# Cross attention with its scores made key by query, the softmax taken over partitions and the division moved to the end

## The chip, the cores and the metric

The kernel runs on one core of one Trainium2 chip. The metric is the device time of one execution in microseconds (us). TensorE (PE) does the matrix products, VectorE (DVE), ScalarE (ACT) and GpSimd (POOL) work element by element, and SyncE (SP) issues most transfers. Each engine executes its own instructions in program order and waits for the others on semaphores.

## The reference

The model is a chain of layers over a state of 8 x 64 rows of 512. The change touches only the cross attention of the first layer, over a context of 8 batches x 1601 rows of 512 (8 key and value heads, 4 query heads for each of them, head size 128):

```python
q = (query @ Wq + bq).reshape(B, L, NKV, G, HDIM)
k_, v_ = jnp.split(kv @ Wkv + bkv, 2, axis=-1)
...
scores = jnp.einsum('blkgd,bmkd->bkglm', q, k) * scale
attn = jax.nn.softmax(scores, axis=-1)
o = jnp.einsum('bkglm,bmkd->blkgd', attn, v).reshape(B, L, NHEAD * HDIM)
return o @ Wo + bo
```

After it come a state-space layer, linear layers, a second context attention, a self attention and a feed-forward layer.

## The kernel before

Every matrix product in this part takes three matmuls (`product`, L51 to L55), since each operand is split into a rounded high half and a low half that holds the rest: hi x hi, hi x lo and lo x hi. So wherever a result of TensorE becomes an operand again, ScalarE writes the high half out of PSUM, VectorE writes the low half, and only then is the PSUM buffer free.

`cross_attention` (L99) works on 64 units: 8 batches b, and in each 8 heads j. One unit has 256 queries (4 query heads x 64 rows, two blocks u of 128) and 1601 keys. The keys stand in 4 tiles of 402 columns (`TILES`, NT = 4), and in 13 chunks of 128 rows that are taken two by two (NC = 13, 7 groups g, the last one a single chunk of 65 rows). For a unit TensorE makes:

- `key_tile`: the transposed keys, 4 tiles x 12 matmuls of 402 columns, through the two buffers of `kv_ps`;
- `value_tile`: the values of two heads at once, for even j only, 7 tiles of 24 matmuls of 256 columns (the last has 12), through the same two buffers;
- `score_tile`: queries on partitions, keys along the row, 2 x 4 tiles x 3 matmuls of 402 columns into `s_ps`. VectorE scales each tile into `prob` and takes its maximum in the same instruction (L491). ScalarE exponentiates a row of 1601 in place and sums it (L414). VectorE multiplies it by the reciprocal of the sum (L502, L504);
- `transposes`: 26 transposes of 128x128 of the normalised probabilities into `t_ps`. ScalarE makes the high half (L435), VectorE the low half (L512), in two slots;
- `pv`: 39 matmuls of 256 columns that multiply the values with the transposed probabilities. ScalarE adds the value bias (L440) and SP stores the result to `o_scratch`.

The order is written out by hand, in the same way for each engine. `group(b, j)` on TensorE interleaves the score tiles of unit j with transposes and `pv` of unit j-1. Then `project` makes the values of j (for even j) and the keys of j+1. So scores, transposes and products of neighbouring units cover each other, and the softmax of unit j runs on ScalarE and VectorE under the projections.

The context of a batch (`ctx_hi`, `ctx_lo`) is split out of `ctx_raw`, which holds all four tiles. SP loads the tiles of the next batch at j = 2. At the end of a batch GpSimd makes four high halves as soon as the last key tiles have been read (L249) and three low halves (L254). VectorE makes the low half of the first tile (L464) between its other instructions. GpSimd also splits the weights and the queries of every unit (L238, L240). For the first batch `queries` (L660) loads and splits the context while the query projection runs.

## Time and profile before

| what | value |
|---|---|
| median of 3 runs | 3098.0 us (3091.99 to 3099.3) |
| the profiled execution, its time | 3095.47 us |
| the profiled execution, its span | 3093.2 us |
| PE, DVE, ACT, POOL busy | 90%, 58%, 39%, 30% of the span |
| cross attention | from 119 us to 2107 us of the span |

The span reaches from the first to the last instruction of the profiled execution; its time also holds the 2.3 us around it. Busy time of PE counts matmuls whose ends overlap the next ones, so for a stream of matmuls the distance from start to start is what one costs. One cycle over all queues of the cross attention is a pair of units, an even and an odd one.

### The profile page before, as it was taken

The numbers are of one execution on the slowest core, as the hardware profiler recorded it, in microseconds if no ns is written. First come the engines' busy times: TensorE is split into PE (matmuls) and PEld (weight loads), VectorE is DVE, ScalarE is ACT, GpSimd is POOL, SyncE is SP. The second block draws the span as 40 slices with busy tenths as digits, with TensorE's granted clock in tenths as the row PEclk, the third lists the DMA queues.
The fourth block names the chain that finished last, engine by engine and source line by source line (L and its number), as shares of the span: only waits on it lengthen the run. The fifth ranks groups of instructions, "written<-read, shape, count | busy, mean of one in ns | idle before, by whom it ended". The sixth has DMA issues, their size and how long they took to land. (4 is left out here: it accounts for less than half of the span.)

```text
span 3093.2 us, 49507 instructions
## 1 busy us (share of the span) xinstructions
PE 2791.6 (90%) x17552; PEld 2517.5 (81%) x17552; DVE 1781.5 (58%) x3298; ACT 1195.9 (39%) x2198; POOL 935.1 (30%) x683
## 2 busy tenths in 40 slices
PE   8899999999999999999999999997865667996878
PEld 6799999999999999999999999996751225774666
DVE  2255545554555455555554555454558997786773
ACT  3234333443334334433433334333343433442542
POOL 3111311412311231131131131200007751585652
PEclk9999999999999999999999999998978988997878
DMA  6210020020011002101012001004230002442100
GB/s 220 84 64 28 29 71 22 28 74 26 21 50 52 26 22 71 35 22 65 28 29 71 22 28 34 22 10 174 89 132 28 0 0 87 141 151 72 46 1 14
DMA packets 92419, 169.18 MB, mean 55 GB/s; under 512 B 8434, under 2 KB 57842, under 8 KB 89098
## 3 DMA queue, kind: packets, MB, share of 16 engines
q1 hardware_dynamic: 81274, 153.54, 15.0%
q10 hardware_dynamic: 10896, 12.39, 1.2%
q8 instruction: 147, 2.41, 0.3%
q14 instruction: 102, 0.84, 0.1%
HBM read 145.92 MB, written 19.73 MB: 54 GB/s over the span
## 5 line engine op out<-in xcount | busy, mean ns | idle before, releaser
L55 PE MATMUL xa_kv_ps<-xa_wv_hi,ctx_lo 128*128 128x256 f32 (+1 forms) x1664 | 469.4, 282 | 0.0
L53 PE MATMUL xa_kv_ps<-xa_wv_hi,ctx_hi 128*128 128x256 f32 (+1 forms) x1664 | 466.7, 280 | 0.0
L54 PE MATMUL xa_kv_ps<-xa_wv_lo,ctx_hi 128*128 128x256 f32 (+1 forms) x1664 | 464.6, 279 | 0.0
L435 ACT ACTIVATE xa_pt_hi<-xa_t_ps 128x512 fp32r<-128x512 f32 (+1 forms) x448 | 253.8, 567 | 422.4 <-PE xa_t_ps L351 422.2
L238 POOL TENSOR_SCALAR xa_wk_hi<-xa_wk_raw 128x512 fp32r<-128x512 f32 x64 | 39.8, 622 | 1169.9 <-DMA xa_wk_raw<-in_xa_wk 1122.2
L53 PE MATMUL xa_kv_ps<-ctx_hi,xa_wk_hi 128*128 128x402 f32 (+1 forms) x1024 | 360.7, 352 | 15.6 <-POOL xa_wk_lo L240 11.0
L512 DVE TENSOR_TENSOR xa_pt_lo<-xa_t_ps,xa_pt_hi 128x512 fp32r<-128x512 f32 (+1 forms) x448 | 291.9, 652 | 120.7 <-ACT xa_pt_hi L435 116.5
L55 PE MATMUL xa_kv_ps<-ctx_hi,xa_wk_lo 128*128 128x402 f32 (+1 forms) x1024 | 356.2, 348 | 0.0
L54 PE MATMUL xa_kv_ps<-ctx_lo,xa_wk_hi 128*128 128x402 f32 (+1 forms) x1024 | 355.5, 347 | 0.0
L491 DVE TENSOR_SCALAR_CACHE_REDUCE xa_prob<-xa_s_ps 128x402 f32<-128x402 f32 (+1 forms) x512 | 289.4, 566 | 99.4 <-PE xa_s_ps L55 99.4
L480 DVE TENSOR_TENSOR xa_v_lo<-xa_kv_ps,xa_v_hi 128x512 fp32r<-128x512 f32 (+1 forms) x224 | 146.3, 653 | 321.6 <-ACT xa_v_hi L408 318.7
L472 DVE SCALAR_TENSOR_TENSOR xa_k_lo<-xa_kv_ps,xa_bk_sb,xa_k_hi 128x402 fp32r<-128x402 f32 (+1 forms) x256 | 162.0, 633 | 258.2 <-ACT xa_k_hi L401 257.4
L54 PEld LDWEIGHTS xa_kv_ps<-xa_wv_lo,ctx_hi 128*128 128x128 f32 (+1 forms) x1664 | 307.9, 185 | 0.0
L55 PEld LDWEIGHTS xa_kv_ps<-xa_wv_hi,ctx_lo 128*128 128x128 f32 (+1 forms) x1664 | 306.0, 184 | 0.0
L53 PEld LDWEIGHTS xa_kv_ps<-xa_wv_hi,ctx_hi 128*128 128x128 f32 (+1 forms) x1664 | 305.6, 184 | 0.0
L401 ACT ACTIVATE xa_k_hi<-xa_kv_ps,xa_bk_sb 128x402 fp32r<-128x402 f32 (+1 forms) x256 | 152.8, 597 | 350.9 <-PE xa_kv_ps L55 350.0
L408 ACT ACTIVATE xa_v_hi<-xa_kv_ps 128x512 fp32r<-128x512 f32 (+1 forms) x224 | 127.1, 568 | 359.4 <-PE xa_kv_ps L55 359.4
L351 PE MATMUL xa_t_ps<-all_ident,xa_prob 128*128 128x128 f32 (+1 forms) x1664 | 256.0, 274 | 5.1 <-DVE xa_prob L504 5.1
L53 PE MATMUL xa_o_ps<-xa_pt_hi,xa_v_hi 128*128 128x256 f32 (+1 forms) x832 | 242.8, 292 | 11.2 <-DVE xa_pt_lo L512 11.0
L1230 PE MATMUL ms_y_ps<-mamba_a_h_c,all_ident 128*128 128x512 f32 x256 | 141.2, 681 | 104.7 <-DVE mamba_a_h_c L1215 104.6
L55 PE MATMUL xa_o_ps<-xa_pt_hi,xa_v_lo 128*128 128x256 f32 (+1 forms) x832 | 233.9, 281 | 0.0
L54 PE MATMUL xa_o_ps<-xa_pt_lo,xa_v_hi 128*128 128x256 f32 (+1 forms) x832 | 233.6, 281 | 0.0
(356 smaller groups left out, 6609.9 us busy)
## 6 DMA issues: line engine op xcount, KB each, us to landing
ca_nat<-in_ctx SPq DMA_DIRECT2D x48, 512.0 KB, 4.8
ctx_raw<-in_ctx_t SPq DMA_DIRECT2D x24, 804.0 KB, 7.0
xa_wk_raw<-in_xa_wk SPq DMA_DIRECT2D x64, 256.0 KB, 2.8
xa_wv_raw<-in_xa_wv SPq DMA_DIRECT2D x32, 512.0 KB, 4.4
q_raw<-in_xa_wq SPq DMA_DIRECT2D x8, 1024.0 KB, 5.1
q_scratch<-q_q_sb ACTq DMA_DIRECT2D x8, 1024.0 KB, 4.4
xa_q_raw<-q_scratch SPq DMA_DIRECT2D x64, 128.0 KB, 2.5
o_scratch<-xa_o_sb SPq DMA_DIRECT2D x64, 128.0 KB, 1.8
```

The lines of the kernel that those rows point to most:

```text
L53: nc.tensor.matmul(out, left[0], right[0], start=first, stop=False)
L54: nc.tensor.matmul(out, left[0], right[1], start=False, stop=False)
L55: return nc.tensor.matmul(out, left[1], right[0], start=False, stop=last)
L351: end = nc.tensor.transpose(t_ps[0:r, n % 2, o:o + P], prob[:, j % 2, u, c * P:c * P + r], ident[:, :])
L401: nc.scalar.activation(k_hi[:, c:c + w], kv_ps[:, n % 2, 0:w], ACT.Identity, bias=bk_sb[:, j % NKV:j % NKV + 1]).then_inc(kv_hi, 1)
L408: nc.scalar.activation(v_hi[0:r, 2 * g:2 * g + m, :], kv_ps[0:r, n % 2, 0:m * 2 * D].rearrange("p (c d) -> p c d", c=m), ACT.Copy).then_in ...
L435: nc.scalar.activation(pt_hi[0:r, n % NPT, 0:m, :], t_ps[0:r, n % 2, 0:m * NQ].rearrange("p (c d) -> p c d", c=m), ACT.Copy).then_inc(t_hi, 1)
L472: nc.vector.scalar_tensor_tensor(out=k_lo[:, c:c + w], in0=kv_ps[:, n % 2, 0:w], scalar=bk_sb[:, j % NKV:j % NKV + 1], in1=k_hi[:, c:c + w ...
L480: nc.vector.tensor_tensor(v_lo[0:r, 2 * g:2 * g + m, :], kv_ps[0:r, n % 2, 0:m * 2 * D].rearrange("p (c d) -> p c d", c=m), v_hi[0:r, 2 * ...
L491: nc.vector.tensor_scalar(prob[:, j % 2, u, c:c + w], s_ps[:, n % 2, 0:w], SCALE, None, ALU.mult, ALU.max, accum_out=tmax[:, u, t:t + 1]). ...
L512: nc.vector.tensor_tensor(pt_lo[0:r, n % NPT, 0:m, :], t_ps[0:r, n % 2, 0:m * NQ].rearrange("p (c d) -> p c d", c=m), pt_hi[0:r, n % NPT, ...
L1230: end = nc.tensor.matmul(y_ps[:, c % 2, :], ident[:, :], by_state(h_c, i % HC)[:, n, :], start=h == 0 and n == 0, stop=h == NH - 1 and n = ...
```

## The change

The scores are made with keys on partitions and queries along the row (`scores`), so that the exponentials stand at once in the layout that the product with the values needs, and the 26 transposes are gone. The maximum and the sum over the keys now go over partitions and chunks:

- ScalarE copies the scores out of PSUM into `st` (two buffers of 13 x 256) in 7 copies. VectorE reduces the chunks to one maximum for each partition and query (`maxima`: two reductions of 6 chunks, which read `st` with the chunks innermost, 1 KB apart, and two maxima of 256 columns).
- TensorE turns the 128 x 256 partial maxima (two transposes), VectorE reduces them and negates (`negated`), ScalarE scales two identities with the result (`diagonal`), and TensorE multiplies them with ones (`spread_maxima`), which puts the negated maximum of each query on all partitions of `bm_ps`.
- VectorE adds it to the scores (`shifted`), ScalarE exponentiates (`exponential`) and makes the high half (`high`), GpSimd the low half (`low`), each in four pieces of 4, 4, 4 and 1 chunks. `pt_hi` and `pt_lo` hold a whole unit, once.
- VectorE sums the chunks of the exponentials (`summed`, again chunks innermost). TensorE adds up over partitions with a matmul with ones in full float32 at the end of `attend`, and `normalise` on VectorE takes the reciprocal of 128 x 256 sums and multiplies the 128 x 256 outputs by it. ScalarE adds the bias.

The order of all queues is new, with one pattern for even and one for odd j. Weights are loaded and split two units ahead. The last reader of the old context is `value_tile` of j = 6, before the scores of j = 7. `ctx_raw` holds two tiles instead of four: the tiles 2 and 3 of the next batch are loaded when GpSimd has finished the tiles 0 and 1, and GpSimd makes all low halves. In `queries` the tiles 2 and 3 are loaded behind the loop over the query weights.

```diff
-        self.raw = scope.sb("raw", [P, KC, self.SE])
+        self.raw = scope.sb("raw", [P, 2, KC, self.TILES[0][1]])
...
                 if j == 2 and not last:
-                    sp.wait_ge(ctx_lo_dve, b * LO_DVE + LO_DVE)
-                    sp.wait_ge(ctx_lo_pool, b * (NT - LO_DVE) + NT - LO_DVE)
-                    context.load(sp, b + 1)
+                    for t in range(2):
+                        sp.wait_ge(ctx_lo_set, b * NT + NT - 1 + t)
+                        context.load(sp, b + 1, t)
                 store(b, j - 1)
+                if j == NKV - 2 and not last:
+                    for t in range(2, NT):
+                        sp.wait_ge(ctx_lo_set, b * NT + NT + t - 1)
+                        context.load(sp, b + 1, t)
...
+            def key_weights(b, j, first=False):
+                pool.wait_ge(wk_in[j % 2], (b * (NKV // 2) + j // 2 + 1) * 16)
+                if not first:
+                    pool.wait_ge(kv_full, b * KV_TILES + key_at(j - 2) + NT)
+                halves(wk_hi[:, j % 2], wk_lo[:, j % 2], wk_raw[:, j % 2], count(b, j, 0)).then_inc(wk_split, 1)
+                pool.wait_ge(q_in[j % 2], (b * (NKV // 2) + j // 2 + 1) * 16)
+                if not first:
+                    pool.wait_ge(s_full, unit(b, j - 1) * NG)
...
             def split_ctx(b, n):
                 for t, (c, w) in enumerate(TILES):
                     pool.wait_ge(ctx_in[t], (n + 1) * 16)
-                    pool.wait_ge(kv_full, kv_done(b, kv_tile(NKV - 1) + t + 1))
+                    used = min(NG, -(-(c + w) // (2 * P)))
+                    pool.wait_ge(kv_full, b * KV_TILES + value_at(NKV - 2) + used)
                     apart(pool, passed)
+                    raw, hi, lo = context.parts(t)
+                    nc.gpsimd.tensor_scalar(hi, raw, 1.0, 1.0, ALU.mult, ALU.mult).then_inc(ctx_hi_set, 1)
+                    pool.wait_ge(ctx_hi_set, n * NT + t + 1)
+                    nc.gpsimd.tensor_tensor(lo, raw, hi.bitcast(F32), ALU.subtract).then_inc(ctx_lo_set, 1)
+            def low(b, j):
+                for p, (a, z) in enumerate(PIECES):
+                    r = rows(z - 1)
+                    pool.wait_ge(hi_set, unit(b, j) * NP + p + 1)
+                    nc.gpsimd.tensor_tensor(pt_lo[0:r, a:z, :], st[0:r, j % 2, a:z, :], pt_hi[0:r, a:z, :].bitcast(F32),
+                                            ALU.subtract).then_inc(lo_set, 1)
...
             def group(b, j, last):
-                weights(b, j)
-                if j == NKV:
+                if not last or j + 2 < NKV:
+                    key_weights(b, j + 2)
+                low(b, j)
+                if j == NKV - 2 and not last:
                     split_ctx(b, b + 1)
+                if j % 2 == 0 and (not last or j + 2 < NKV):
+                    value_weights(b, j + 2)
...
+            def scores(b, j):
+                pe.wait_ge(q_split, unit(b, j) + 1)
+                seen = -1
+                for g in range(NG):
+                    n = j * NG + g
+                    pe.wait_ge(s_free, b * (NKV * NG) + n + 1)
+                    for c in range(2 * g, min(2 * g + 2, NC)):
+                        r = rows(c)
+                        t = (c * P + r - 1) // TILES[0][1]
+                        if t > seen:
+                            pe.wait_ge(kv_free, b * KV_TILES + key_at(j) + t + 3)
+                            seen = t
+                        s = slice(c * P, c * P + r)
+                        o = (c % 2) * NQ
+                        end = product(nc, s_ps[0:r, n % 2, o:o + NQ], (k_hi[:, s], k_lo[:, s]),
+                                      (q_hi[:, j % 2], q_lo[:, j % 2]), True, True)
+                    end.then_inc(s_full, 1)
+            def turn_maxima(b, j):
+                pe.wait_ge(mx_set, unit(b, j) + 1)
+                for u in range(NU):
+                    end = nc.tensor.transpose(mt_ps[:, u * P:(u + 1) * P], mx[:, 0, u * P:(u + 1) * P], ident[:, :])
+                end.then_inc(mt_full, 1)
+            def spread_maxima(b, j):
+                pe.wait_ge(diag_set, unit(b, j) + 1)
+                nc.tensor.matmul(bm_ps[:, 0:NQ], ones_r[:, :], diag[:, :], start=True, stop=True).then_inc(bm_full, 1)
+            def attend(b, j):
+                pe.wait_ge(on_set, unit(b, j) + 1)
+                pe.wait_ge(kv_free, b * KV_TILES + value_at(j) + NG + 2)
+                d = slice((j % 2) * D, (j % 2 + 1) * D)
+                for p, (a, z) in enumerate(PIECES):
+                    pe.wait_ge(lo_set, unit(b, j) * NP + p + 1)
+                    for c in range(a, z):
+                        r = rows(c)
+                        product(nc, o_ps[:, j % 2, 0:NQ], (v_hi[0:r, c, d], v_lo[0:r, c, d]),
+                                (pt_hi[0:r, c], pt_lo[0:r, c]), c == 0, c == NC - 1)
+                pe.wait_ge(sum_set, unit(b, j) + 1)
+                nc.tensor.matmul(o_ps[:, j % 2, NQ:2 * NQ], ones[:, :], sums[:, 2, :], start=True, stop=True
+                                 ).then_inc(o_full, 1)
...
+            def group(b, j, last, alone=False):
+                scores(b, j)
+                keys = list(range(NT)) if has_keys(j, last) else []
+                if j % 2:
+                    attend(b, j - 1)
+                else:
+                    for _ in range(2):
+                        key_tile(b, j + 1, keys.pop(0))
+                turn_maxima(b, j)
+                if keys:
+                    key_tile(b, j + 1, keys.pop(0))
+                spread_maxima(b, j)
+                for t in keys:
+                    key_tile(b, j + 1, t)
+                if j % 2 == 0:
+                    if not alone:
+                        attend(b, j - 1)
+                    for g in range(NG):
+                        value_tile(b, j, g)
...
+            def copies(b, j):
                 for g in range(NG):
+                    act.wait_ge(s_full, b * (NKV * NG) + n + 1)
+                    nc.scalar.activation(st[0:r, j % 2, 2 * g:2 * g + m, :],
+                                         s_ps[0:r, n % 2, 0:m * NQ].rearrange("p (c q) -> p c q", c=m),
+                                         ACT.Copy).then_inc(s_free, 1)
+            def diagonal(b, j):
+                act.wait_ge(nmx_set, unit(b, j) + 1)
+                for u in range(NU):
+                    end = nc.scalar.activation(diag[:, u * P:(u + 1) * P], ident[:, :], ACT.Copy, scale=nmx[:, u:u + 1])
+                end.then_inc(diag_set, 1)
+            def exponential(b, j, p):
+                a, z = PIECES[p]
+                t = st[0:rows(z - 1), j % 2, a:z, :]
+                act.wait_ge(sub_set, unit(b, j) * NP + p + 1)
+                nc.scalar.activation(t, t, ACT.Exp, scale=SCALE).then_inc(exp_set, 1)
+            def high(b, j, p):
+                a, z = PIECES[p]
+                r = rows(z - 1)
+                act.wait_ge(exp_set, unit(b, j) * NP + p + 1)
+                act.wait_ge(o_full, unit(b, j) + 1)
+                nc.scalar.activation(pt_hi[0:r, a:z, :], st[0:r, j % 2, a:z, :], ACT.Copy).then_inc(hi_set, 1)
+            def with_bias(b, j):
+                act.wait_ge(on_set, unit(b, j) + 3)
+                nc.scalar.activation(o_sb[:, j % 2], o_sb[:, j % 2], ACT.Identity,
                                      bias=bv_sb[:, j:j + 1]).then_inc(o_free, 1)
...
+            def group(b, j, last, alone=False):
+                copies(b, j)
+                if j % 2 == 0:
+                    if not alone:
+                        high(b, j - 1, 2)
+                        high(b, j - 1, 3)
+                    key_tile(b, j + 1, 0)
+                    key_tile(b, j + 1, 1)
+                    diagonal(b, j)
+                    exponential(b, j, 0)
+                    key_tile(b, j + 1, 2)
+                    exponential(b, j, 1)
+                    key_tile(b, j + 1, 3)
+                    exponential(b, j, 2)
+                    exponential(b, j, 3)
+                    high(b, j, 0)
+                    high(b, j, 1)
+                    value_tile(b, j, 0)
+                    high(b, j, 2)
+                    if not alone:
+                        with_bias(b, j - 1)
+                    high(b, j, 3)
+                    for g in range(1, NG):
+                        value_tile(b, j, g)
+                else:
+                    keys = has_keys(j, last)
+                    diagonal(b, j)
+                    if keys:
+                        key_tile(b, j + 1, 0)
+                    with_bias(b, j - 1)
+                    exponential(b, j, 0)
+                    if keys:
+                        key_tile(b, j + 1, 1)
+                    exponential(b, j, 1)
+                    exponential(b, j, 2)
+                    if keys:
+                        key_tile(b, j + 1, 2)
+                    exponential(b, j, 3)
+                    high(b, j, 0)
+                    if keys:
+                        key_tile(b, j + 1, 3)
+                    high(b, j, 1)
...
+            def by_query(j, a, z):
+                return st[:, j % 2, a:z, :].rearrange("p c q -> p q c")
+            def maxima(b, j):
+                n = unit(b, j)
+                for h in range(2):
+                    dve.wait_ge(s_free, n * NG + (h + 1) * HALF // 2 + 2)
+                    nc.vector.tensor_reduce(mx[:, h, :], by_query(j, h * HALF, (h + 1) * HALF), AX_X,
+                                            ALU.max).then_inc(mx_step, 1)
+                dve.wait_ge(mx_step, n * 3 + 2)
+                nc.vector.tensor_tensor(mx[:, 0, :], mx[:, 0, :], mx[:, 1, :], ALU.max).then_inc(mx_step, 1)
+                r = rows(NC - 1)
+                dve.wait_ge(mx_step, n * 3 + 3)
+                dve.wait_ge(s_free, n * NG + NG + 2)
+                nc.vector.tensor_tensor(mx[0:r, 0, :], mx[0:r, 0, :], st[0:r, j % 2, NC - 1, :], ALU.max).then_inc(mx_set, 1)
+            def negated(b, j):
+                dve.wait_ge(mt_full, unit(b, j) + 1)
+                nc.vector.tensor_reduce(nmx[:, :], mt_ps[:, 0:NQ].rearrange("p (u k) -> p u k", u=NU), AX_X, ALU.max,
+                                        negate=True).then_inc(nmx_set, 1)
+            def shifted(b, j, p):
+                a, z = PIECES[p]
+                r = rows(z - 1)
+                t = st[0:r, j % 2, a:z, :]
+                dve.wait_ge(bm_full, unit(b, j) + 1)
+                nc.vector.tensor_tensor(t, t, bm_ps[0:r, 0:NQ].unsqueeze(1).broadcast_to([r, z - a, NQ]),
+                                        ALU.add).then_inc(sub_set, 1)
+            def summed(b, j, h):
+                n = unit(b, j)
+                a, z = PIECES[2 * h][0], PIECES[2 * h + 1][1]
+                dve.wait_ge(exp_set, n * NP + 2 * h + 2)
+                nc.vector.tensor_reduce(sums[:, h, :], by_query(j, a, z), AX_X, ALU.add).then_inc(sum_part, 1)
+                if h == 1:
+                    dve.wait_ge(sum_part, n * 2 + 2)
+                    nc.vector.tensor_tensor(sums[:, 2, :], sums[:, 0, :], sums[:, 1, :], ALU.add).then_inc(sum_set, 1)
+            def normalise(b, j):
+                n = unit(b, j)
+                dve.wait_ge(o_full, n + 2)
+                nc.vector.reciprocal(rden[:, :], o_ps[:, j % 2, NQ:2 * NQ]).then_inc(rden_set, 1)
+                dve.wait_ge(rden_set, n + 1)
+                dve.wait_ge(o_out[j % 2], (b * (NKV // 2) + j // 2 + 1) * 16)
+                nc.vector.tensor_tensor(o_sb[:, j % 2], o_ps[:, j % 2, 0:NQ], rden[:, :], ALU.mult).then_inc(on_set, 1)
...
+            def group(b, j, last, alone=False):
+                maxima(b, j)
+                if j % 2 == 0:
+                    key_tile(b, j + 1, 0)
+                    key_tile(b, j + 1, 1)
+                    negated(b, j)
+                    shifted(b, j, 0)
+                    key_tile(b, j + 1, 2)
+                    shifted(b, j, 1)
+                    key_tile(b, j + 1, 3)
+                    shifted(b, j, 2)
+                    shifted(b, j, 3)
+                    summed(b, j, 0)
+                    if not alone:
+                        normalise(b, j - 1)
+                    summed(b, j, 1)
+                    for g in range(NG):
+                        value_tile(b, j, g)
+                else:
+                    keys = has_keys(j, last)
+                    negated(b, j)
+                    normalise(b, j - 1)
+                    shifted(b, j, 0)
+                    if keys:
+                        key_tile(b, j + 1, 0)
+                    shifted(b, j, 1)
+                    if keys:
+                        key_tile(b, j + 1, 1)
+                    shifted(b, j, 2)
+                    shifted(b, j, 3)
+                    if keys:
+                        key_tile(b, j + 1, 2)
+                    summed(b, j, 0)
+                    if keys:
+                        key_tile(b, j + 1, 3)
+                    summed(b, j, 1)
+            drive(dve, first, group, lambda b: normalise(b, NKV - 1))
...
-            context.load(sp, 0)
+            for t in range(2):
+                context.load(sp, 0, t)
             with sp.Fori(0, NKV // 2 - 1) as h:
                 for i in range(2):
                     sp.wait_ge(w_lo_set, 2 * h + i + 1)
                     sp.dma_start(raw[:, i], wq[2 * h + 2 + i]).then_inc(w_in[i], 16)
+            for t in range(2, len(context.TILES)):
+                sp.wait_ge(context.lo_set, t - 1)
+                context.load(sp, 0, t)
```

## Rows read from the trace of the kernel before

**Rows 1.** Windows: us, busy us of PE, PEld, DVE, ACT, POOL, PE clock, DMA share, GB/s.

```profile
177.00:2106.90 1929.90, 1894.41 (x13395) 1854.06 (x13393) 1039.82 (x2302) 753.95 (x1222) 435.96 (x353) 0.99 0.12 38
...
854.30:867.10 12.80, 12.41 (x63) 12.28 (x64) 5.81 (x12) 6.65 (x10) 3.02 (x4) 0.87 0.14 42
```

**Rows 2.** Timeline of ScalarE, its instruction that ends a unit (start us, us).

```profile
607.58 0.47 ACT L440 ACTIVATE xa_o_sb<-xa_o_ps,xa_bv_sb 128x256 f32<-128x256 f32 x1 [2.77 <-PE xa_o_ps L55]
...
751.34 0.47 ACT L440 ACTIVATE xa_o_sb<-xa_o_ps,xa_bv_sb 128x256 f32<-128x256 f32 x1 [1.24 <-PE xa_o_ps L55]
...
811.56 0.47 ACT L440 ACTIVATE xa_o_sb<-xa_o_ps,xa_bv_sb 128x256 f32<-128x256 f32 x1 [1.24 <-PE xa_o_ps L55]
...
854.27 0.47 ACT L440 ACTIVATE xa_o_sb<-xa_o_ps,xa_bv_sb 128x256 f32<-128x256 f32 x1 [2.77 <-PE xa_o_ps L55]
...
1102.75 0.47 ACT L440 ACTIVATE xa_o_sb<-xa_o_ps,xa_bv_sb 128x256 f32<-128x256 f32 x1 [2.78 <-PE xa_o_ps L55]
```

**Rows 3.** Timeline of TensorE inside a group, and of its float32 matmuls elsewhere.

```profile
802.76 0.60 PE L351 MATMUL xa_t_ps<-all_ident,xa_prob 128*128 128x128 f32 x4
803.11 0.43 PE L53 MATMUL xa_s_ps<-xa_k_hi,xa_q_hi 128*128 128x396 f32 x1
...
803.75 0.28 PE L53 MATMUL xa_o_ps<-xa_pt_hi,xa_v_hi 128*128 128x256 f32 x1
803.87 0.28 PE L54 MATMUL xa_o_ps<-xa_pt_lo,xa_v_hi 128*128 128x256 f32 x1
...
2445.05 1.98 PE L1230 MATMUL ms_y_ps<-mamba_a_h_c,all_ident 128*128 128x512 f32 x4 [1.33 <-DVE mamba_a_h_c L1215]
```

**Rows 4.** Timeline of ScalarE under the projections.

```profile
814.40 0.60 ACT L408 ACTIVATE xa_v_hi<-xa_kv_ps 128x512 fp32r<-128x512 f32 x1 [0.75 <-PE xa_kv_ps L55]
...
817.24 0.60 ACT L408 ACTIVATE xa_v_hi<-xa_kv_ps 128x512 fp32r<-128x512 f32 x1 [0.63 <-PE xa_kv_ps L55]
...
832.48 0.60 ACT L401 ACTIVATE xa_k_hi<-xa_kv_ps,xa_bk_sb 128x402 fp32r<-128x402 f32 x1 [2.10 <-PE xa_kv_ps L55]
834.68 0.60 ACT L401 ACTIVATE xa_k_hi<-xa_kv_ps,xa_bk_sb 128x402 fp32r<-128x402 f32 x1 [1.60 <-PE xa_kv_ps L55]
```

**Rows 5.** Groups by shape, ScalarE and VectorE (count, busy us, mean ns, idle before).

```profile
L936 ACT ACTIVATE mp_w_hi<-mp_raw 128x1024 fp32r<-128x1024 f32 x7 | 7.3, 1048 | 1.5 <-PEq L29 1.5
...
L480 DVE TENSOR_TENSOR xa_v_lo<-xa_kv_ps,xa_v_hi 128x512 fp32r<-128x512 f32 x192 | 132.9, 692 | 305.9 <-ACT xa_v_hi L408 303.0
L472 DVE SCALAR_TENSOR_TENSOR xa_k_lo<-xa_kv_ps,xa_bk_sb,xa_k_hi 128x402 fp32r<-128x402 f32 x192 | 121.9, 635 | 256.7 <-ACT xa_k_hi L401 255.9
L1215 DVE TENSOR_TENSOR mamba_a_h_c<-ms_h_ps,mamba_a_c_all 128x1024 f32<-128x1024 f32 x64 | 77.3, 1208 | 0.0
...
L2269 DVE TENSOR_REDUCE sa_nmx<-sa_s_sb 128x8 f32<-128x512 f32 x16 | 11.0, 686 | 0.5
```

**Rows 6.** Groups by shape, reciprocals and the scan on VectorE.

```profile
L1203 DVE TENSOR_TENSOR_SCAN ms_h_ps<-ms_h_ps,mamba_a_d_bu 128x1024 f32<-128x1024 f32 x64 | 146.2, 2285 | 1.5 <-ACT ms_h_ps L1154 1.5
...
L502 DVE RECIPROCAL xa_rden<-xa_den 128x1 f32<-128x1 f32 x128 | 20.3, 158 | 139.0 <-ACT xa_prob L414 139.0
...
L1055 DVE RECIPROCAL mr_ms<-mr_ms 128x12 f32<-128x12 f32 x1 | 0.2, 228 | 0.4 <-ACT mr_ms L1090 0.4
```

**Rows 7.** Groups by shape, GpSimd.

```profile
L240 POOL TENSOR_TENSOR xa_wv_lo<-xa_wv_raw,xa_wv_hi 128x1024 fp32r<-128x1024 f32 x32 | 76.8, 2399 | 2.7
...
L254 POOL TENSOR_TENSOR ctx_lo<-ctx_raw,ctx_hi 128x1608 fp32r<-128x1608 f32 x14 | 53.3, 3836 | 0.0
...
L249 POOL TENSOR_SCALAR ctx_hi<-ctx_raw 128x1608 fp32r<-128x1608 f32 x21 | 32.0, 1538 | 2.4 <-PE xa_kv_ps L55 2.4
```

**Rows 8.** One line's instructions on VectorE (duration ns min/median/max): L464, then L512.

```profile
L464 DVE TENSOR_TENSOR ctx_lo<-ctx_raw,ctx_hi x28: 568/1712/2416, 349.0 to 1844.3; 128x402 fp32r<-128x402 f32 x28
...
L512 DVE TENSOR_TENSOR xa_pt_lo<-xa_t_ps,xa_pt_hi x448: 410/692/694, 166.5 to 2105.2; 128x512 fp32r<-128x512 f32 x128, 65x256 fp32r<-65x256 f32 x22
```

**Rows 9.** DMA issues: count, KB each, median us to landing.

```profile
ctx_raw<-in_ctx_t SPq DMA_DIRECT2D x24, 804.0 KB, 7.0
```

373 lines of the change are left out of this document (108 added, 265 removed).

## The prediction

> **What bounds the kernel now.** The windows view shows the cross attention first: from 177 to 2107 us TensorE is busy 1894 of 1930 us at a clock of 0.99 of full speed, VectorE 1040, ScalarE 754, GpSimd 436 [rows 1]. So time is gained there only by fewer TensorE instructions, or lost by new waits of TensorE. The timeline of the instruction that ends a unit gives the cycle: a pair of units takes 811.56 - 751.34 = 60.2 us [rows 2]. TensorE's own steps add up to the same: a value tile every 2.84 us and a key tile every 2.20 us [rows 4], a score tile 0.64 us, four transposes 0.35 us, a 256-column matmul every 0.12 us [rows 3]. For a pair that is values 6.5 x 2.84 = 18.5, keys 8 x 2.20 = 17.6, scores 16 x 0.64 = 10.2, transposes 52 x 0.088 = 4.6 and products with the values 78 x 0.118 = 9.2, together 60.1 us. In a plain pair TensorE does not wait at all. The change of a batch costs extra: from 607.58 to 854.27 is 246.7 us, from 854.27 to 1102.75 is 248.5, against 4 x 60.2 = 240.9 [rows 2], so 5.8 or 7.6 us, the latter where the clock fell to 0.87 over 13 us [rows 1]. Seven such changes cost some 45 us.
>
> **TensorE's instructions after it.** Per pair the 52 transposes go (-4.6). The scores become 78 matmuls of 256 columns, 9.2 instead of 10.2 (-1.0). Added are 4 transposes and 2 matmuls with ones in the rounded format, 0.35 + 0.3 with their changes of format, and 2 float32 matmuls of 256 columns. Four of those with 512 columns take 1.98 us, of which the last one's latency is about 0.6, so one costs 0.46 us and half as many columns 0.25, taken as 0.35 with the change of format [rows 3]. Sum 55.9 us, 4.3 less than now. The whole question is what the waits put back, so I lay out one pair, from the durations in the rows. A step begins when its engine is free and its input has come, 0.05 us later.
>
> **Durations.** ScalarE: 0.60 for a copy out of PSUM [rows 4], 1.05 for a piece of 1024, 0.4 for one of 256. VectorE: low halves 0.69 (values) and 0.64 (keys), 1.21 for `shifted` of 1024, about 0.42 for 256; a reduction of 512 contiguous elements takes 0.686, which with its fixed 0.15 is one element a cycle, so 1.75 for 1536, 2.29 for 2048 and 1.5 for 1280 [rows 5]. No row reads elements 1 KB apart as `maxima` and `summed` do. The lower bound is that contiguous rate; the upper bound is the nearest VectorE row with two cycles for an element, the scan with 2285 ns for 1024 [rows 6], that is 3.35, 4.4 and 2.8 us. I take the lower, because it is the row of the same instruction. The reciprocal takes 158 ns (or a little less) for 1 element and 228 for 12, 6.4 to 7.6 ns an element [rows 6], so 1.8 to 2.1 us for the new 256; I take 2.1. GpSimd: 2.4 for a low half of 1024, 0.8 for 256 [rows 7].
>
> **Even unit** (t = 0: TensorE begins its scores). Scores end at 4.6, two key tiles at 9.0. The maxima: first reduction from the third copy at 2.95, second from the sixth at 5.1 to 6.85, two small maxima to 7.75, in time for the turn at 9.0. Key tile 2 runs to 11.5; the negated maximum (10.9) and the diagonals (11.4) are ready by then, the spread maximum stands at 11.8. Key tile 3, `attend` of j-1 and its matmul of sums run to 18.8, value tiles 0 and 1 to 24.5. Tile 2 needs the low half of tile 0, and this stands at the end of VectorE's list: shift 0 (to 13.1), low half of key 2, which waits while ScalarE makes exponential 0 ahead of the high half (to 15.3), shift 1 (16.4), low half of key 3, again behind an exponential (18.7), shifts 2 and 3 (20.1), first sum (22.2), reciprocal and product of j-1 (24.6), second sum (26.5), low half (27.1). TensorE stands idle from 24.5 to 27.1, **2.6 us**. The other five tiles end at 39.9. The high halves end on ScalarE at about 25 and GpSimd has the low halves by 31, hidden.
>
> **Odd unit** (from its scores). Scores to 4.6, `attend` of j-1 to 9.5, which hides the maxima; turn, key tile 0 to 12.0, spread maximum at 12.3. VectorE: negated, reciprocal and product (12.8), shift 0 (13.9), low half of key 0 (14.5, key tile 2 waits 0.15), and so on. Key tiles end at 18.9. The next scores fill two buffers by 20.3 and then need ScalarE, whose list before the copies still holds exponentials 2 and 3, high half 0, key 3 and high half 1: it comes to the first copy at 21.5, done at 22.1. Idle **1.85 us**. The next even unit so begins, as counted above, at 20.7. The pair takes 39.9 + 20.7 = **60.6 us**: 55.9 of work and 4.7 of waits.
>
> **What GpSimd takes from VectorE.** `ctx_lo` on VectorE, two inputs in SBUF, takes 0.57 us at best, 1.71 in the median and up to 2.42 beside GpSimd's own, while the low half with one input in PSUM never leaves 0.69 [rows 8]. The Trainium skill says the same (GPSIMD Engine Reference, Specifications: SBUF interfaces shared with VectorE for instructions with two SBUF inputs), and the trace agrees. The change adds GpSimd's 32 low pieces a batch of 8 and puts VectorE's small maxima and sums of two SBUF tiles among them. With the median's excess cut to 256 columns, 0.7 to 0.8 us each: the second sum's addition at t = 26 in the even unit lies under low piece 1 (24.9 to 27.3), +0.8 before value tile 2. In the odd unit the same addition runs to 25, so the next unit's first reduction starts 1.3 later than counted and its two small maxima fall under low piece 2; the turn then waits until 10.4 instead of 9.0, +1.4. Bounds: 0 (they fall into gaps) and 4 us (also the maxima of the odd unit). I take 2.2, a pair of **62.8 us**.
>
> **Batch changes.** The last reader of the old context is value tile 6 at t = 39.9 of j = 6. GpSimd is free after the low halves at 30.5 and needs 1.54 + 3.84 a tile [rows 7]: tile 0 at 35.9, tile 1 at 41.3. Tile 2 is loaded only from 35.9, landing 7.0 later [rows 9], done at 48.4, tile 3 at 53.9. TensorE wants them at 49.7, 51.9, 54.4 and 56.6. The low halves of VectorE (28 x 1.6 us) go away too. So I count the 45 us as gained, with 2.7 us of room. In `queries` the loads and splits of tiles 2 and 3 move behind the last query weights; I cost them at nothing, under the query projection, which lasts until shortly before the first key tile at 119 us. GpSimd needs 2 x 5.4 us for them, which is the price if that cover is gone. The start and the tail after the last unit come out equal within about 2 us.
>
> **Sum.** 32 pairs x (62.8 - 60.2) = +83, batches -45: +38 us on the profiled execution's 3095.5 (the median of the runs is 3098.0, 2.5 above it). Forecast 3134 us, slower by 1.2%. The change breaks even at a pair of 61.6 us. For pairs from 60.2 to 65.0 the time is 3050 to 3204.
>
> **Rivals.**
> - *The waits are not there* (25%). If VectorE's list before value tile 0's low half is 2.6 us shorter and ScalarE reaches the copies 1.9 us earlier, the pair is its work, 55.9 us: -138 - 45, 2912 us; with half of the waits left 2990. For it speaks that VectorE has over 5 us of slack elsewhere in the pair; against it that the chain in the even unit is twelve instructions in fixed order, ten of them with a row.
> - *Strided reductions cost two cycles an element* (20%). Then each unit has 1.6 x 2 + 2.1 + 1.3 = 6.6 us more on VectorE. By the same layout value tile 2 waits until t = 36, VectorE ends the odd unit 5 us later than TensorE's scores, and the turn waits 5 more: a pair of 71.7 us, +368 - 45, 3418 us. Nothing in the profile excludes it. The Trainium skill speaks for it (SBUF — State Buffer, section on Door 1, the DMA port swizzle: accesses that each go to a new 16-byte line pay a penalty, four float32 being the free stride); no row here shows it.
> - *The batch change becomes GpSimd's* (3%). Its room is 2.7 us after some 31 us of work in a row. If VectorE slows these instructions by a quarter, tile 3 comes 5 us late, seven times: +35, 3169 us.
> - *The clock* is inside the first case: gaps of 2.6 and 1.9 us within 60 are like those before the fall to 0.87 [rows 1], and one such fall a pair costs up to 1.7 us, which the upper end of 65 holds.
>
> **Chances and range.** The forecast case has 52%: of it 11 faster, 8 within 0.3%, 33 slower. With the rivals: faster by over 0.3% 0.36, within 0.3% (about what a measurement of this kernel can tell from no change) 0.08, slower 0.56. The cases lie on both sides, so the range must reach to both, 2920 to 3430 us; the forecast case alone has 3050 to 3204.
>
> **What would show it.** The profile after should have PE idle before `xa_kv_ps` released by DVE `xa_v_lo`, about 2.6 us 32 times, and before `xa_s_ps` released by ACT's copies, about 1.9 us; `TENSOR_REDUCE` of 1536 at 1.75 us (3.35 for the rival); `RECIPROCAL` of 256 near 2.1 us; a batch without the 5.8 us. The forecast is wrong above all if the reductions or the reciprocal have another rate, since each microsecond on VectorE's list in the even unit is 32 us of the total.

## The result and the profile after

The changed kernel takes 3457.6 us in the median of 4 runs, the kernel before 3096.4: a ratio of 1.117 (95% interval 1.115 to 1.119), slower by 361 us. I had forecast 3134 us, slower by 1.2%, and a range of 2920 to 3430. The direction was right, the size was not. The profiled execution takes 3461.05 us with a span of 3459.2. From the end of the cross attention to the end of the span both kernels take 984 to 987 us, so all of the loss lies in the cross attention.

The windows view of the changed kernel, first the cross attention, then one pair of units, answers to [rows 1]:

```profile
177.00:2475.80 2298.80, 1957.88 (x13084) 1880.86 (x13082) 1540.47 (x1351) 976.77 (x1601) 927.63 (x614) 0.92 0.10 32
890.90:962.60 71.70, 62.23 (x418) 59.86 (x418) 48.43 (x44) 31.08 (x52) 25.33 (x19) 0.93 0.08 23
```

TensorE now is idle for 9.5 us of a pair, and its clock, 0.99 before, is 0.92. The ScalarE instruction that ends a unit, in the timeline, gives the cycle, as in [rows 2]:

```profile
409.27 0.50 ACT L453 ACTIVATE xa_o_sb<-xa_o_sb,xa_bv_sb 128x256 f32<-128x256 f32 x1
...
702.60 0.50 ACT L453 ACTIVATE xa_o_sb<-xa_o_sb,xa_bv_sb 128x256 f32<-128x256 f32 x1
...
890.38 0.51 ACT L453 ACTIVATE xa_o_sb<-xa_o_sb,xa_bv_sb 128x256 f32<-128x256 f32 x1 [1.67 <-DVE xa_o_sb L576]
...
962.10 0.51 ACT L453 ACTIVATE xa_o_sb<-xa_o_sb,xa_bv_sb 128x256 f32<-128x256 f32 x1 [1.67 <-DVE xa_o_sb L576]
```

A pair takes 962.10 - 890.38 = 71.7 us, 11.5 more than before; 32 of them make 368 us. A batch takes 702.60 - 409.27 = 293.3 us, 6.5 more than four such pairs (counted from other units, a batch takes 291 to 296 us), so the change of batch costs about what it did.

What TensorE waits for in the cross attention (us in total, times, longest):

```profile
PE xa_kv_ps L53 <- DVE xa_v_lo L527: 164.6, 31, 5.4
PE xa_mt_ps L355 <- DVE xa_mx L546: 104.7, 38, 3.0
PE xa_s_ps L53 <- ACT xa_st L428: 45.8, 31, 1.5
```

These are the waits that the forecast named: before value tile 2 (2.6 us by the layout, 3.4 with GpSimd's share; found 5.3 us a pair), for ScalarE's copies (1.85, found 1.5), and for the turn of the maxima (the two transposes of the partial maxima) in the even unit (1.4, found 3.0). VectorE's groups by shape show why it is late:

```profile
L539 DVE TENSOR_REDUCE xa_mx<-xa_st 128x256 f32<-128x1536 f32 x128 | 369.4, 2927 | 87.6 <-ACT xa_st L428 87.6
L565 DVE TENSOR_REDUCE xa_sums<-xa_st 128x256 f32<-128x2048 f32 x64 | 249.3, 3896 | 0.0
L565 DVE TENSOR_REDUCE xa_sums<-xa_st 128x256 f32<-128x1280 f32 x64 | 154.8, 2419 | 0.0
L527 DVE TENSOR_TENSOR xa_v_lo<-xa_kv_ps,xa_v_hi 128x512 fp32r<-128x512 f32 x192 | 129.4, 687 | 375.1 <-ACT xa_v_hi L418 375.1
L573 DVE RECIPROCAL xa_rden<-xa_o_ps 128x256 f32<-128x256 f32 x64 | 111.7, 1746 | 5.4 <-PE xa_o_ps L373 5.4
```

The reductions take 2.93, 3.90 and 2.42 us where I had taken 1.75, 2.29 and 1.5; the reciprocal 1.75 where I had 2.1. The end of VectorE's list in an even unit stands in its timeline as it was laid out, only later:

```profile
884.23 3.99 DVE L565 TENSOR_REDUCE xa_sums<-xa_st 128x256 f32<-128x2048 f32 x1
888.14 1.74 DVE L573 RECIPROCAL xa_rden<-xa_o_ps 128x256 f32<-128x256 f32 x1
889.92 0.42 DVE L576 TENSOR_TENSOR xa_o_sb<-xa_o_ps,xa_rden 128x256 f32<-128x256 f32 x1
890.26 2.37 DVE L565 TENSOR_REDUCE xa_sums<-xa_st 128x256 f32<-128x1280 f32 x1
892.66 1.08 DVE L568 TENSOR_TENSOR xa_sums<-xa_sums 128x256 f32<-128x256 f32 x1
893.66 1.28 DVE L527 TENSOR_TENSOR xa_v_lo<-xa_kv_ps,xa_v_hi 128x512 fp32r<-128x512 f32 x2
```

TensorE resumes after 5.04 us:

```profile
894.39 0.58 PE L53 MATMUL xa_kv_ps<-xa_wv_hi,ctx_hi 128*128 128x256 f32 x1 [5.04 <-DVE xa_v_lo L527]
```

Its clock is then low, as short windows over the same pair show:

```profile
888.00:894.00 6.00, 1.35 (x12) 1.14 (x10) 5.93 (x6) 2.00 (x4) 6.00 (x4) 0.99 0.28 82
894.00:896.40 2.40, 2.01 (x9) 2.01 (x10) 0.93 (x2) 0.00 (x0) 0.32 (x1) 0.50 0.04 15
...
939.00:941.50 2.50, 0.60 (x4) 0.27 (x2) 2.50 (x1) 0.59 (x1) 2.42 (x4) 1.00 0.00 0
941.50:948.50 7.00, 5.94 (x19) 5.64 (x20) 3.03 (x7) 0.69 (x2) 1.51 (x3) 0.51 0.00 0
948.50:955.00 6.50, 6.50 (x50) 6.48 (x49) 3.28 (x5) 3.08 (x4) 0.00 (x0) 1.00 0.00 0
```

At 0.50 TensorE runs at 1.2 GHz instead of 2.4: in the timeline key tile 2, from its first matmul (943.11) to the one that spreads the maxima (947.29), takes 4.18 us instead of 2.3. Some 10 us of each pair pass at the lower level, part of them idle.

### The profile page after: what moved, and what is told of

It reads as the page before. It is cut to its first block and busy times, and to the rows that moved or that the text cites. A ratio compares the mean times of both kernels' runs of the same rounds, so it can differ in the third digit from the quotient of the medians.

```text
span 3459.2 us, 47676 instructions
## 1 busy us (share of the span) xinstructions
PE 2838.3 (82%) x17168; PEld 2529.2 (73%) x17168; DVE 2287.7 (66%) x2310; ACT 1421.5 (41%) x2582; POOL 1430.2 (41%) x949
## 5 line engine op out<-in xcount | busy, mean ns | idle before, releaser
L279 POOL TENSOR_TENSOR xa_pt_lo<-xa_st,xa_pt_hi 128x1024 fp32r<-128x1024 f32 (+1 forms) x256 | 503.1, 1993 | 976.2 <-ACT xa_pt_hi L449 976.2
L53 PE MATMUL xa_kv_ps<-xa_wv_hi,ctx_hi 128*128 128x256 f32 (+1 forms) x1664 | 509.0, 306 | 172.3 <-DVE xa_v_lo L527 170.6
L53 PEld LDWEIGHTS xa_kv_ps<-xa_wv_hi,ctx_hi 128*128 128x128 f32 (+1 forms) x1664 | 338.6, 203 | 180.4 <-DVE xa_v_lo L527 177.3
L539 DVE TENSOR_REDUCE xa_mx<-xa_st 128x256 f32<-128x1536 f32 x128 | 369.4, 2927 | 87.6 <-ACT xa_st L428 87.6
L565 DVE TENSOR_REDUCE xa_sums<-xa_st 128x256 f32<-128x2048 f32 (+1 forms) x128 | 404.0, 3157 | 0.0
L54 PEld LDWEIGHTS xa_kv_ps<-xa_wv_lo,ctx_hi 128*128 128x128 f32 (+1 forms) x1664 | 340.2, 204 | 0.8
L442 ACT ACTIVATE xa_st<-xa_st 128x1024 f32<-128x1024 f32 (+1 forms) x256 | 226.3, 896 | 277.9 <-DVE xa_st L558 274.1
L558 DVE TENSOR_TENSOR xa_st<-xa_st,xa_bm_ps 128x1024 f32<-128x1024 f32 (+1 forms) x256 | 253.6, 1012 | 107.5 <-PE xa_bm_ps L360 107.5
L53 PE MATMUL xa_s_ps<-xa_q_hi,xa_k_hi 128*128 128x256 f32 (+1 forms) x832 | 253.6, 305 | 57.1 <-ACT xa_st L428 45.8
L428 ACT ACTIVATE xa_st<-xa_s_ps 128x512 f32<-128x512 f32 (+1 forms) x448 | 246.4, 565 | 98.5 <-PE xa_s_ps L55 81.9
```

Of the source, the lines that this page charges most:

```text
L53: nc.tensor.matmul(out, left[0], right[0], start=first, stop=False)
L54: nc.tensor.matmul(out, left[0], right[1], start=False, stop=False)
L279: nc.gpsimd.tensor_tensor(pt_lo[0:r, a:z, :], st[0:r, j % 2, a:z, :], pt_hi[0:r, a:z, :].bitcast(F32), ALU.subtract).then_inc(lo_set, 1)
L428: nc.scalar.activation(st[0:r, j % 2, 2 * g:2 * g + m, :], s_ps[0:r, n % 2, 0:m * NQ].rearrange("p (c q) -> p c q", c=m), ACT.Copy).then_i ...
L442: nc.scalar.activation(t, t, ACT.Exp, scale=SCALE).then_inc(exp_set, 1)
L539: nc.vector.tensor_reduce(mx[:, h, :], by_query(j, h * HALF, (h + 1) * HALF), AX_X, ALU.max).then_inc(mx_step, 1)
```

## The experiments

All start from the changed kernel. Times are medians of 4 runs or more beside the kernel before, whose own median stayed between 3094.3 and 3097.2; `strides` is one run of 3439.0 us, used for its durations alone.

### Reductions that read neighbouring elements

```diff
-                    nc.vector.tensor_reduce(mx[:, h, :], by_query(j, h * HALF, (h + 1) * HALF), AX_X,
+                    nc.vector.tensor_reduce(mx[:, h, :], in_row(j, h * HALF, (h + 1) * HALF), AX_X,
...
+            def in_row(j, a, z):
+                return st[:, j % 2, a:z, :].rearrange("p c q -> p (c q)").rearrange("p (q c) -> p q c", c=z - a)
```

**contig_both** (maxima and sums):

> The four reductions of a unit read the same number of elements of the scores as after the change, but lying next to each other, so the maxima and sums are of other elements; all the rest stays. Theory (the distance of 1 KB between the elements of a reduction is what costs): 1536 elements take 1.75 us instead of 2.93, 2048 take 2.3 instead of 3.9, 1280 take 1.5 instead of 2.4, TensorE's wait before value tile 2 falls from 5.6 to 1 to 3 us a pair, the turn's wait from 3.0 to under 1.5; pair 61 to 65 us, 3110 to 3240 us in all. Rival (short groups of 5 to 8 elements for each output cost, whatever their distance): the durations stay at 2.9, 3.9 and 2.4 us and the time stays at 3457 us.

**contig_max** (maxima alone):

> Only the two reductions for the maxima read their elements next to each other (they are maxima of other elements). If distance is the cost: VectorE gets 2.4 us a unit back, the turn's wait of 3.0 us in the even unit goes nearly away, value tile 2 waits some 3 us instead of 5.6; pair 66 to 68 us, 3280 to 3340 us. If TensorE's waits do not come from the reductions: 3457 us.

**contig_sum** (sums alone):

> Only the two reductions for the sums read their elements next to each other (they are sums of other elements). If distance is the cost: VectorE gets 2.5 us a unit back, value tile 2 waits some 3 us instead of 5.6, and the turn of the even unit waits 0.5 to 1.5 us instead of 3.0, since VectorE ends the odd unit earlier; pair 65 to 68 us, 3250 to 3340 us. If distance costs nothing: 3457 us.

Measured: 3238.6, 3330.4 and 3351.1 us. Groups by shape of the first:

```profile
L542 DVE TENSOR_REDUCE xa_mx<-xa_st 128x256 f32<-128x1536 f32 x128 | 221.1, 1746 | 107.8 <-ACT xa_st L428 107.8
L568 DVE TENSOR_REDUCE xa_sums<-xa_st 128x256 f32<-128x2048 f32 x64 | 145.6, 2275 | 0.0
...
L568 DVE TENSOR_REDUCE xa_sums<-xa_st 128x256 f32<-128x1280 f32 x64 | 94.4, 1475 | 0.0
L571 DVE TENSOR_TENSOR xa_sums<-xa_sums 128x256 f32<-128x256 f32 x64 | 91.1, 1423 | 2.2
L545 DVE TENSOR_TENSOR xa_mx<-xa_mx 128x256 f32<-128x256 f32 x64 | 66.5, 1038 | 2.2
```

1746, 2275 and 1475 ns are the rates forecast from [rows 5]. So the distance of 1 KB makes an element cost 1.6 to 1.7 times as much, and short groups cost nothing. The rival fell. The distance is worth 219 us, 127 for the maxima alone and 107 for the sums alone. The sums alone gave less than the 117 us or more expected: the turn still waits up to 2.5 us there, not 0.5 to 1.5. This is the kernel that my sum described, and it still takes 105 us more than the 3134 forecast: pairs of 65.3 us, not 62.8.

### How far apart is free

```diff
+            def apart_by(j, a, z, k):
+                return st[:, j % 2, a:z, :].rearrange("p c q -> p (c q)").rearrange("p (a c k) -> p a k c", k=k, c=z - a)
```

**strides** (k = 2 and 4 for the maxima, 8 and 32 for the sums):

> Each of the four reductions of a unit reads the same number of elements, with the elements of one output 8 bytes apart (first maxima), 16 bytes (second maxima), 32 bytes (first sums, 2048 elements) and 128 bytes (second sums, 1280 elements); maxima and sums are of other elements. Theory of a free distance up to 16 bytes: the maxima take 1.75 us each, the sums 3.9 and 2.4 us as at 1 KB. Theory of any distance costing: all four as at 1 KB (2.9, 2.9, 3.9, 2.4). Theory of cost by large distance alone: 1.75, 1.75, 2.3 and 1.5 us.

Timeline of VectorE in a unit, first the maxima 8 bytes apart, then those 16 bytes apart; and its groups:

```profile
613.21 1.75 DVE L543 TENSOR_REDUCE xa_mx<-xa_st 128x256 f32<-128x1536 f32 x1 [2.18 <-ACT xa_st L428]
615.58 2.95 DVE L543 TENSOR_REDUCE xa_mx<-xa_st 128x256 f32<-128x1536 f32 x1 [0.62 <-ACT xa_st L428]
```

```profile
L571 DVE TENSOR_REDUCE xa_sums<-xa_st 128x256 f32<-128x2048 f32 x64 | 269.0, 4202 | 0.0
L571 DVE TENSOR_REDUCE xa_sums<-xa_st 128x256 f32<-128x1280 f32 x64 | 155.6, 2431 | 0.0
```

Eight bytes are free, 16 cost as much as 1 KB, and 32 a little more (4.20 against 3.90 us). None of my three theories fits: the free distance ends below 16 bytes. The Trainium skill (SBUF — State Buffer, section Door 1) puts the limit at 16-byte lines that want at least two hits each, and that half of its rule fits which of the four are slow, though not that 32 bytes cost more than 1 KB; its other half, that four float32 are the free stride, does not hold here.

### The same computation with pairs of chunks side by side

```diff
-        st = sc.sb("st", [P, 2, NC, NQ])
+        st = sc.sb("st", [P, 2, NG, NQ, 2])
...
+                return st[:, j % 2, a // 2:(z + 1) // 2].rearrange("p g q c -> p q g c")
```

**pairs:**

> The same computation as after the change, but the scores are stored with two neighbouring chunks of a query side by side (8 bytes), so that a reduction reads two elements next to each other and then goes on 2 KB away; ScalarE, VectorE and GpSimd read and write this layout elsewhere. Theory (what costs is one access for each 16-byte line; two in a line are free): the maxima take 1.75 us, the sums of 2048 2.3 us, the last sum now has 1536 elements and 1.75 us; if the other instructions keep their durations the time is that of the kernel with neighbouring elements, 3230 to 3260 us. Rivals: a jump of 2 KB costs even with two in a line (durations half way, 2.3 us and 3.1 us: 3350 us), or the layout slows the exponentials and high halves on ScalarE or the low pieces on GpSimd, which their rows will show.

Measured: 3294.5 us. Groups of VectorE, then of ScalarE:

```profile
L551 DVE TENSOR_REDUCE xa_mx<-xa_st 128x256 f32<-128x1536 f32 x128 | 223.4, 1749 | 124.4 <-ACT xa_st L440 124.4
L577 DVE TENSOR_REDUCE xa_sums<-xa_st 128x256 f32<-128x2048 f32 x64 | 145.7, 2276 | 0.0
```

```profile
L454 ACT ACTIVATE xa_st<-xa_st 128x1024 f32<-128x1024 f32 x192 | 221.7, 1155 | 229.9 <-DVE xa_st L570 228.9
L461 ACT ACTIVATE xa_pt_hi<-xa_st 128x1024 fp32r<-128x1024 f32 x192 | 214.1, 1132 | 0.0
```

Two neighbours and then a jump of 2 KB run at the full rate, as the two hits in a line would have it. Only 163 of the 219 us come back, and 3230 to 3260 us were expected. ScalarE takes 8 to 9% longer on this layout (1155 and 1132 ns against 1061 and 1047), which is the second rival, and the first fold of the maxima (VectorE's instruction that combines two partial results) now takes 1.32 us, against 1.04 with neighbouring elements. No run separates the two.

### The order of VectorE's list

```diff
                     summed(b, j, 0)
+                    value_tile(b, j, 0)
                     if not alone:
                         normalise(b, j - 1)
                     summed(b, j, 1)
-                    for g in range(NG):
+                    for g in range(1, NG):
```

**value_first:**

> The changed kernel with one line moved on VectorE: in the even unit the low half of value tile 0 stands right behind the first sum, ahead of reciprocal, product and second sum. Theory (the wait before value tile 2 is the end of VectorE's list): the low half comes 4.6 us or more earlier, the wait of 5.6 us a pair falls to 1 us or less, unless ScalarE's high half of value tile 0 is late, and value tile 3 waits for the low half of tile 1 up to 2.5 us instead; pair 68 to 70 us, 3340 to 3400 us. Rival (the time of VectorE in the whole pair decides): the turn of the maxima waits longer by what is gained here and the time stays within 10 us of 3457.

Measured: 3339.3 us, a pair of 68.4. Waits of TensorE:

```profile
PE xa_mt_ps L355 <- DVE xa_mx L546: 104.1, 38, 3.0
PE xa_kv_ps L53 <- DVE xa_v_lo L527: 75.7, 31, 2.5
```

One moved line is worth 118 us. The wait before value tile 2 has gone over to value tile 3 (2.5 us), and the turn waits as before, so the rival fell. So the place in the list weighs as much here as its length: the faster maxima alone gave 127 us, the faster sums alone 107.

### VectorE against GpSimd

```diff
-                nc.vector.tensor_tensor(mx[:, 0, :], mx[:, 0, :], mx[:, 1, :], ALU.max).then_inc(mx_step, 1)
+                nc.vector.tensor_tensor(mx[:, 0, :], mt_ps[:, 0:NQ], mx[:, 1, :], ALU.max).then_inc(mx_set, 1)
...
-                    nc.vector.tensor_tensor(sums[:, 2, :], sums[:, 0, :], sums[:, 1, :], ALU.add)
+                    nc.vector.tensor_tensor(sums[:, 2, :], mt_ps[:, 0:NQ], sums[:, 1, :], ALU.add)
```

**contig_port** (with neighbouring elements):

> The kernel with neighbouring elements in all four reductions (other elements are reduced), in which VectorE folds maxima and sums through a PSUM buffer, so that no instruction of its folds reads two inputs from SBUF. Theory (VectorE stands still for a whole GpSimd instruction when both want SBUF): the additions of 256 elements fall from 1.42 us to 0.42, the maxima from 1.04 and 0.64 to 0.42, the wait before value tile 2 from 3.1 to some 2 us, that of the turn from 0.6 to nothing: 3190 to 3210 us against 3239. Rival (the folds are slow for another reason, as their dependence on the instruction before): durations and time stay, 3239 us.

**port_only** (reductions as in the changed kernel):

> The changed kernel with nothing else changed than that VectorE folds its partial maxima and sums through PSUM, so that no fold reads two inputs from SBUF; the same computation. In the changed kernel the additions take 1.03 us in the median, the first maxima 0.43 us and up to 2.6, the second 0.42 or more. Theory (the slow reductions have moved the maxima out of GpSimd's way, so the conflict costs less here than in the kernel with neighbouring elements, where it was 97 us): 0.6 us a pair before value tile 2 and 0.3 to 0.5 at the turn, 2 us at each batch change, 3410 to 3430 us. Rival (same conflict as there): 3360 us.

Measured: 3142.4 us against 3238.6, and 3427.6 against 3457.6. Groups of the first:

```profile
L548 DVE TENSOR_TENSOR xa_mt_ps<-xa_mt_ps,xa_st 65x256 f32<-65x256 f32 x64 | 27.4, 429 | 7.2
L550 DVE TENSOR_TENSOR xa_mx<-xa_mt_ps,xa_mx 128x256 f32<-128x256 f32 x64 | 27.2, 425 | 2.2
...
L574 DVE TENSOR_TENSOR xa_sums<-xa_mt_ps,xa_sums 128x256 f32<-128x256 f32 x64 | 27.2, 425 | 2.2
```

With one input in PSUM the folds take 0.43 us, whatever GpSimd does; with two in SBUF up to 2.6. The gain of 96 us, 3.0 a pair, is two to three times what I expected of this run and more than the 2.2 in the forecast. The waits themselves shrank by 1.5 us a pair (before value tile 2 from 3.1 to 2.2, at the turn from 0.6 to nothing); with them went many of the clock's falls (mean clock 0.99 against 0.97 from 177 to 1900 us), and a pair without a fall takes 61.9 us, one with a fall 63.4. In the changed kernel the same conflict costs 30 us. At one of its batch changes a fold of 256 elements takes 2.49 us: it starts just behind a GpSimd instruction of 2.36 us and ends just after it:

```profile
694.67 2.36 POOL L241 TENSOR_TENSOR xa_wv_lo<-xa_wv_raw,xa_wv_hi 128x1024 fp32r<-128x1024 f32 x1
...
694.82 2.49 DVE L542 TENSOR_TENSOR xa_mx<-xa_mx 128x256 f32<-128x256 f32 x1
```

The Trainium skill (SBUF — State Buffer, section Who interferes with whom) calls the shared pair of ports an exclusive lock; the trace agrees.

### TensorE's clock

```diff
+                if g == 2:
+                    idle(64)
...
+            def idle(count):
+                for _ in range(count):
+                    nc.tensor.matmul(mt_ps[:, NQ:NQ + P], ones_r[:, :], ones_r[:, :], start=True, stop=True)
```

**warm:**

> The changed kernel plus 64 short matmuls of 128 columns on TensorE (into PSUM columns that nothing reads) ahead of value tile 2 and 32 ahead of the turn in the even unit, where TensorE stands idle for 5.6 and 3.0 us; at full clock they take some 3.8 and 1.9 us. Theory (TensorE's clock falls to 1.2 GHz after these idle stretches, 10.2 us of each pair, which costs 5 us of work a pair): the falls go away and the time falls by up to 32 x 5 = 160 us, to 3300 to 3340 us, though work is added and VectorE's list is as long as before. Rival (the falls do no harm, since VectorE sets the end anyway): 3457 us or more.

**warm2** (44 and 24 instead of 64 and 32):

> As the run with extra matmuls, but 44 before value tile 2 and 24 before the turn, which at the 0.108 us that one took there make 4.8 and 2.6 us and so end before VectorE does. Theory (the falls of the clock cost 4 us of TensorE's work a pair: key tile 2 4.18 us instead of 2.30, key tile 3 0.4, five value tiles 1.2, the rest 0.5): clock 0.99 to 1.00 through the cross attention, pair 67.7 us, 3310 to 3340 us. Rival (the first run had nearly all of the gain, the rest is VectorE's): 3380 to 3400 us.

Measured: 3398.8 and 3360.0 us, so adding work to TensorE makes the kernel up to 98 us faster, though both runs stayed above the time expected. In the first the clock stays at 1.00, but the 96 matmuls added to each pair take 0.11 us each, not 0.06, and outlast the idle stretches. In the second they fit, with waits of 0.6 and 0.4 us left behind them. Its windows around value tile 2 show that one of the two falls remains:

```profile
846.30:853.60 7.30, 7.30 (x64) 7.27 (x62) 7.27 (x5) 4.69 (x6) 3.80 (x2) 1.00 0.01 2
...
857.80:861.20 3.40, 3.36 (x16) 3.36 (x17) 0.58 (x1) 0.00 (x0) 0.00 (x0) 0.53 0.00 0
861.20:872.00 10.80, 10.80 (x93) 10.80 (x92) 2.42 (x4) 2.40 (x4) 0.00 (x0) 0.99 0.01 2
```

Before that fall TensorE was busy throughout, with value tiles and then the added matmuls, but for the last 0.65 us. A pair takes 68.6 us against 71.7, and the remaining fall costs 1.4 (tiles 2 to 6 in 14.4 us instead of 13.0). The saving of 3.1 and this 1.4 make 4 to 4.5 us a pair, an estimate of 130 to 145 us in all for what the falls cost the changed kernel.

### A third buffer for the scores

```diff
-        s_ps = sc.ps("s_ps", [P, 2, 512])
-        mt_ps, bm_ps = sc.ps("mt_ps", [P, 512]), sc.ps("bm_ps", [P, 512])
+        s_ps = sc.ps("s_ps", [P, 3, 512])
+        mt_ps = sc.ps("mt_ps", [P, 512])
```

**contig_port3:**

> The kernel with neighbouring elements in the reductions (other elements are reduced) and folds through PSUM, with a third buffer for the score tiles (the turned and the spread maxima share one PSUM bank for it). Theory (TensorE's scores take 5.3 us a unit instead of 4.6 because two buffers wait for ScalarE's copy at every second tile, and the wait of 1.5 us for the copies of the even unit is a matter of one buffer): scores 4.6 to 4.7 us, the wait 0.8 us, a pair 2.0 us shorter: 3070 to 3090 us against 3142. Rival (ScalarE's copies are the bound, not the number of buffers): the time stays within 15 us.

Measured: 3101.5 us against 3142.4, 41 us instead of the 52 to 72 expected. The wait for copies fell from 1.5 to 0.9 us, but this kernel's mean clock in the cross attention is 0.98 against 0.99: a fall comes with most pairs (61.6 us with one, 60.1 without).

### Everything together

```diff
                     if not alone:
                         normalise(b, j - 1)
                     value_tile(b, j, 0)
                     summed_part(b, j, 0)
                     value_tile(b, j, 1)
                     summed_part(b, j, 1)
```

**v1:**

> The whole computation, with the pair layout, one reduction of all 14 chunk places for the sums (3584 elements, 3.8 us, without an addition), the maxima folded through PSUM, VectorE's low half of value tile 0 ahead of the sum, ScalarE's high halves of value tiles 0 and 1 and of key tile 3 earlier and one high piece moved behind the next copies. Theory (waits and reductions are the whole loss): no wait before value tile 2, under 1 us before the copies and at the turn, the clock stays up; a pair of 58 to 60 us, 3020 to 3090 us. Rival (the clock falls anyway or VectorE's list stays the bound): pair over 62 us, over 3130 us.

**v2:**

> The whole computation: the kernel with pair layout, folds through PSUM and new order, with the third score buffer, and the sum of the even unit in two parts around the low half of value tile 1. Theory (the work of TensorE is all that is left): scores 4.7 us instead of 5.4, no wait before value tiles 2 and 3, the wait for copies under 0.3 us; pair 57.0 to 57.5 us instead of 59.8, 2970 to 2990 us. Rival (the copies of this layout, 0.64 us each, now pace the scores): pair 58.5 us, 3020 us.

Measured: 3060.3 us, a ratio to before of 0.989 (0.987 to 0.990), and 2993.4 us, 0.966 (0.965 to 0.968). Both do the whole computation. v1 lies in its forecast range, v2 just above it. A pair of v2 in the windows view, and its longest waits of TensorE in the cross attention (the one of 9.5 us comes once, in the last unit, and the kernel after the change has one of 9.3 there):

```profile
706.90:764.70 57.80, 56.99 (x420) 55.81 (x419) 38.31 (x42) 32.42 (x52) 25.45 (x18) 1.00 0.09 28
```

```profile
PE xa_mt_ps L367 <- DVE xa_mx L560: 10.3, 31, 0.7
PE xa_o_ps L54 <- POOL xa_pt_lo L291: 9.5, 1, 9.5
PE xa_s_ps L54 <- ACT xa_st L440: 7.0, 30, 0.3
```

This pair takes 57.8 us with a clock of 1.00. In its timeline the steps of TensorE add up to 57.1 us and the waits to 0.7. It beats the kernel before by 103 us.

## Why the prediction was wrong

**The step that failed** is the duration of the strided reductions, "I take the lower, because it is the row of the same instruction". The row was of the same instruction and of another distance between its elements. Measured: 2.93, 3.90 and 2.42 us for 1.75, 2.29 and 1.5, which is 4.9 us more a unit. Undone, it gives back 219 us of the 324 that the forecast missed.

**The rest, in the kernel with neighbouring elements** (65.3 us a pair against 62.8; 3238.6 us against 3134):
- TensorE's work: 57.1 us, read off v2, instead of 55.9. In its timeline keys take 18.1 instead of 17.6, scores 9.5 for 9.2, and the parts around the maxima and the sums 1.6 for some 1.35.
- Two score buffers: TensorE waits for ScalarE's copies inside the scores, which no term held. Both units take 5.3 us beside the wait listed next, where v2's third buffer makes it 4.6 and 4.9; 1.1 us a pair.
- Waits of 3.1, 1.5 and 0.6 us, where 4.7 + 2.2 were forecast: the layout by hand was 1.7 too high.
- The clock: 1.7 us a pair, which I had named but left inside the case. The gaps before the fall to 0.87 that I compared mine with were 1.2 and 0.5 us, at a batch change; the 3.1 us before value tile 2 bring a fall in every plain pair.
- 57.1 + 1.1 + 5.2 + 1.7 = 65.1, for 65.3 measured. That is 2.5 us over forecast, 80 us in all.
- Batch changes: 264.5 us for a batch of this kernel (263 to 266 elsewhere), 3.2 above four pairs, so some 22 of the 45 us did not come. In the changed kernel 6.5 us remain; its trace shows idle time of 1.6 to 2.7 us before the scores of j = 1, then at times scores at the lower clock (6.6 us instead of 5.3), and 1.8 us before the turn of j = 7, where VectorE's fold takes 2.49 us beside GpSimd's split of the value weights. No run separates these, and their cause stays open.

**In the changed kernel** the same sum is 57.1 + 1.1 + waits of 5.0, 3.0 and 1.5 + 4.0 of clock = 71.7, as measured.

**What held:** which waits come and where; the breakeven near 61.6 us (v1 at 59.8 is faster, contig_port3 at 61.6 takes 3101.5, within 0.2% of the kernel before); the conflict with GpSimd; and the context in 2 slots, since no wait of TensorE in the cross attention is put down to the context. A kernel with four slots was not run.

**The rival** with two cycles an element gave the measured pair of 71.7 us, by luck: it had 6.6 us more a unit on VectorE where there were 4.9, and no clock and no score buffers. Its 3418 us still lie 40 below the measured time, since it too counted the batch changes as gained. I had given it 20%. The measured duration lies between the two bounds (2.93 us between 1.75 and 3.35), nearer to the upper one, and I had taken the lower.
